# Attention batch: 128-row score stacks, and the next batch's filter and h products in a new place

## The chip, the cores and the metric

The program runs on one core of a Trainium2 chip. The metric is the device time of one execution in microseconds (us). A core has a matrix engine (TensorE, PE in the profile, with its weight loads as PEld), a vector engine (VectorE, DVE), a scalar engine (ScalarE, ACT), GpSimd (POOL) and a queue engine (SyncE, SP) that here only issues transfers. Each engine runs its own instructions in program order and waits on semaphores.

## What is computed

Eight sequences of 750 rows with 256 columns (751 rows after the filter) pass a causal filter of 32 taps with two folded weight matrices (giving h), windowed attention with 16 heads of 16 columns, and a feed-forward layer of 8 experts, of which each row uses two. All of it is fp32.

```python
s = conv(x_pad, kernel)                          # 32 taps per column
h = (s @ Wv.T + bv * sum(decay_w)) @ Wo.T + bo
q, k, v = split(layernorm(h) @ W_qkv)            # 16 heads of 16
scores = q k^T / 4 + mask                        # key j of query i: i-64 < j <= i
h = h + (softmax(scores) @ v) @ W_out
xn2 = layernorm(h)
probs = softmax(xn2 @ router_w.T); top_w, top_idx = top_k(probs, 2)
a = silu(g) * u                                  # g, u: halves of xn2 @ w_in[e] + b_in[e]
out = h + sum over the two experts of top_w * (a @ w_out[e] + b_out[e])
```

## The kernel before

**Stages.** A sequence is a batch, padded to 768 rows (`SP_`, six tiles of 128). Turn t does the head of batch t (everything up to attention) and the tail of batch t-1 (output projection, second norm, routing, scatter of rows to the experts' slots in memory). Turn 0 has no tail and turn 8 no head. After turn 8 a loop runs 104 expert tiles of 128 rows; the change does not touch it.

**A turn on TensorE**, in program order: filter products (`filtered`, L989 to L1000), h products (L1013), transposes of the last batch's attention rows (`attn_t`, L979), their output projection (`proj`, L1013), transposes of the normalised rows (`xn_t`), queries, keys and values (L943), transposes of the second norm's rows (`xn2_t`), twelve first fills of maxima (L1025 and L1028), routing products (L943 into out_bank), and a loop over 24 score blocks m.

**Scores.** Scores are taken for 64 queries against 128 keys of 8 heads at a time. A group of six blocks is a chunk g (two halves of the rows by two sets of 8 heads: four chunks). To keep fp32 accuracy each operand is split into a rounded high part (fp32r) and the rest. For the exponent the row maximum is wanted first, with queries on rows: `block_scores(f)` puts a mask product of 512 columns and four products of 128 columns (one per pair of heads) into a bank, and DVE takes the maxima (L809). `maxima_back(g)` transposes the negated maxima of a chunk (L1038), ACT copies them (L592) and SP lays them out as a row by DMA (`place_maxima`, L374). `scores(m)` then forms the scores again with keys on rows: a mask and maximum product of 512 columns (L1047), then high by high, high by low and low by high (L1051 to L1053), each 512 columns wide over a block-diagonal tile `q_blocks` (8 heads of 16 rows by 8 times 64 columns, zero off the diagonal). `q_blocks` is filled head by head by SP (`place_queries`, L366, eight DMAs per chunk) in three slots for four chunks. ACT takes the exponent (L587), `values(m)` multiplies by v (L1068, eight heads), DVE copies the result (L820), and `out_back` turns it back (L1079).

**Order.** Fills of PSUM go through two rings of three banks, one drained by ACT and one by DVE; ACT_ORDER and DVE_ORDER list the fills of a turn, and `FILL_AT`, `MAXIMA_AT`, `OUT_AT` and `RANK_AT` say after which m of the loop the second half of the maxima, the transposes and the ranks come. A fill waits until the one three before it has been drained. SP and POOL work in order too: POOL issues the loads of x, the powers for the norms and twelve row scatters per turn (L533).

**The expert weights.** `w_in` (4 MB) is loaded by SP after the last batch's scores (L404) into memory that `q_blocks` used. ACT rounds it into a high part (L568), DVE subtracts for the low part (L670); both are split in two around the last batch's routing.

## Time and profile before

| | us |
|---|---|
| median of 3 runs | 1211.2 (1210.56 to 1214.18) |
| the profiled execution | 1217.81 |
| its span | 1216.1 |
| PE busy in the span | 1052.4 (87%) |
| DVE busy | 630.9 (52%) |
| ACT busy | 360.6 (30%) |
| POOL busy | 328.9 (27%) |

PE means that a matrix product was somewhere in the array; the products overlap, so the cost of one in a stream is the distance between the starts of two, not its duration. A row of the timeline gives the start, the busy time, the engine, the line, the operation with what it writes and reads, the count merged into the row, and in brackets the idle time ahead of it with what ended it. The waits view sums such idle time by pairs. The windows view gives the busy time of every engine in a stretch, with the granted clock (1.00 is 2.4 GHz, 0.50 is 1.2 GHz) and the load of the 16 DMA engines.

### The profile page before, as it was taken

What the parts mean: (1) busy time and instruction counts of PE and PEld (TensorE: products, weight loads), DVE (VectorE), ACT (ScalarE), POOL (GpSimd) and SP (SyncE); (2) the same over time, 40 slices, a digit from 0 to 9 for tenths busy, and PEclk for the clock granted to TensorE, in tenths of its full rate; (3) what the DMA queues carried; (4) which work ended last, traced back from release to release, by engine and by line L of the source; (5) the groups of instructions that cost most, each with busy time, mean ns of one, the idle gap of its engine ahead of it and who ended that gap; (6) DMA issues with size and microseconds to landing.
All of it is one profiled execution on the core that took longest, in us unless ns stands there. A gap on an engine that the chain in (4) does not pass through costs nothing. (4 is left out here: it accounts for less than half of the span.)

```text
span 1216.1 us, 23977 instructions
## 1 busy us (share of the span) xinstructions
PE 1052.4 (87%) x8061; PEld 808.9 (67%) x8125; DVE 630.9 (52%) x1655; ACT 360.6 (30%) x733; POOL 328.9 (27%) x287
## 2 busy tenths in 40 slices
PE   4688999999899899899899989985089999999990
PEld 3366776776677677678677667754067777887870
DVE  3743545365265355454536436533656666676650
ACT  4122223223232222222222323222133443443430
POOL 3400100400310310230040031031434555555541
PEclk9689989999899998998999999896589999999995
DMA  2220130140141132123114013119435566666547
GB/s 89 47 47 12 54 64 15 56 114 16 54 104 27 50 81 50 33 82 62 20 61 105 16 54 83 24 47 375 129 66 92 91 95 95 95 96 95 90 71 220
DMA packets 107058, 93.57 MB, mean 77 GB/s; under 512 B 63160, under 2 KB 100160, under 8 KB 106072
## 3 DMA queue, kind: packets, MB, share of 16 engines
q1 hardware_dynamic: 83600, 53.00, 18.1%
q0 software_dynamic: 22016, 37.85, 15.8%
q10 hardware_dynamic: 1360, 1.58, 0.4%
q8 instruction: 57, 0.93, 0.4%
q14 instruction: 25, 0.20, 0.1%
HBM read 37.28 MB, written 42.15 MB: 65 GB/s over the span
## 5 line engine op out<-in xcount | busy, mean ns | idle before, releaser
L533 POOL DMA_INDIRECT x_slots<-xn,slot_now x96 | 96.2, 1002 | 405.0 <-DVE slot_now L764 374.1
L1285 POOL DMA_INDIRECT sums<-y,rows x104 | 161.8, 1556 | 146.0 <-DVE y L1346 111.9
L587 ACT ACTIVATE probs<-act_bank 128x512 f32<-128x512 f32 x192 | 114.7, 597 | 270.6 <-PE act_bank L1053 270.6
L809 DVE TENSOR_REDUCE neg_max<-dve_bank 128x4 f32<-128x512 f32 x192 | 126.4, 689 | 131.9 <-PE dve_bank L1028 131.0
L1028 PE MATMUL dve_bank<-k_high,q_blocks 128*128 128x128 f32 x768 | 137.5, 315 | 0.0
L1051 PE MATMUL act_bank<-q_blocks,k_high 128*128 128x512 f32 x192 | 124.7, 649 | 0.0
L1028 PEld LDWEIGHTS dve_bank<-k_high,q_blocks 128*128 128x128 f32 x768 | 120.3, 199 | 5.6
L1409 PE MATMUL y_bank<-x_h_xn,prod_t 128*128 x416 | 107.9, 383 | 0.0
L1047 PE MATMUL act_bank<-qmask_and_max,query_mask 66*128 66x512 bf16 x192 | 81.9, 427 | 26.5 <-DMA qmask_and_max<-max_t 26.4
L1402 PE MATMUL in_bank<-w_in_high,rows_high 128*128 x208 | 92.6, 445 | 3.7 <-issue 3.4
L820 DVE COPY out_t<-out_bank 128x256 f32<-128x256 f32 x96 | 40.6, 423 | 103.9 <-PE out_bank L1068 103.9
L943 PE MATMUL dve_bank<-xnt,wqkv_sb 128*128 128x384 f32 (+2 forms) x256 | 87.6, 502 | 6.1 <-ACT xnt L581 6.1
L1326 DVE TENSOR_TENSOR hid<-in_bank,biases 128x512 f32<-128x512 f32 x104 | 71.9, 692 | 38.7 <-PE in_bank L1402 38.5
L1402 PE MATMUL in_bank<-w_in_high,rows_low 128*128 x208 | 83.6, 402 | 0.0
L1402 PE MATMUL in_bank<-w_in_low,rows_high 128*128 x208 | 83.4, 401 | 0.0
L1053 PE MATMUL act_bank<-q_blocks,k_low 128*128 128x512 f32 x192 | 83.1, 433 | 0.0
L1052 PE MATMUL act_bank<-q_blocks,k_high 128*128 128x512 f32 x192 | 83.1, 433 | 0.0
L1346 DVE SCALAR_TENSOR_TENSOR y<-biases,rows,y_bank 128x256 f32<-128x256 f32 x104 | 50.0, 480 | 58.4 <-PE y_bank L1409 58.4
L1305 ACT COPY prod_t<-turn_bank 128x256 f32<-128x256 f32 x104 | 38.7, 373 | 138.4 <-PE turn_bank L1428 138.4
L943 PEld LDWEIGHTS dve_bank<-xnt,wqkv_sb 128*128 128x128 f32 x256 | 49.2, 195 | 43.4 <-issue 18.0
L1409 PEld LDWEIGHTS y_bank<-x_h_xn,prod_t 128*128 128x128 f32 x416 | 71.8, 193 | 5.6
L1386 PE MATMUL row_bank<-ident,rows 128*128 128x128 f32 x208 | 40.9, 279 | 34.4 <-DMA rows<-x_slots 34.1
(189 smaller groups left out, 1739.4 us busy)
## 6 DMA issues: line engine op xcount, KB each, us to landing
rows<-x_slots SPq DMA_DIRECT2D x104, 129.0 KB, 2.5
q_blocks<-q_split SPq DMA_DIRECT2D x256, 48.0 KB, 2.4
sums<-h_kept SPq DMA_DIRECT2D x8, 768.0 KB, 3.7
out<-sums SPq DMA_DIRECT2D x8, 736.0 KB
x_h_xn<-in_x POOLq DMA_DIRECT2D x8, 640.0 KB, 5.0
w_in_staged<-in_w_in_t SPq DMA_DIRECT2D x1, 4096.0 KB, 21.5
v_b<-v_a SPq DMA_DIRECT2D x8, 408.0 KB, 3.9
v_b<-v_a SPq DMA_DIRECT2D x8, 340.0 KB, 5.2
```

Of the source, the lines that this page charges most:

```text
L533: pool.indirect_dma_start(out=x_slots, out_offset=bass.IndirectOffsetOnAxis(ap=slot_now[:, k, i:i + 1], axis=0), in_=xn2[:, i, :], in_offs ...
L587: act.activation(probs[:, m % 3, :, :], bank.rearrange("p (h q) -> p h q", h=HC), ACT.Exp).then_inc(act_copied, 1)
L809: dve.tensor_reduce(neg_max[:, g, j * PAIRS:(j + 1) * PAIRS], bank.rearrange("p (a k) -> p a k", a=PAIRS), AX.X, ALU.max, negate=True).the ...
L943: last = pe.matmul(out, stationary(c), moving(c), start=(c == 0), stop=(c == DC - 1))
L1028: last = pe.matmul(bk[:, pair * P:(pair + 1) * P], q_blocks[:, g % SLOTS, 0, j, 2 * pair:2 * pair + 2, :].rearrange("p a q -> p (a q)"), k ...
L1047: pe.matmul(bk, query_mask[:, min(n, 1), :], qmask_and_max[:, g % 2, j * HC * W:(j + 1) * HC * W], start=True, stop=False)
L1051: pe.matmul(bk, k_high[:, c, keys], queries[0], start=False, stop=False)
L1052: pe.matmul(bk, k_high[:, c, keys], queries[1], start=False, stop=False)
L1053: pe.matmul(bk, k_low[:, c, keys], queries[0], start=False, stop=True).then_inc(act_filled, 1)
L1285: pool.indirect_dma_start(out=sums, out_offset=bass.IndirectOffsetOnAxis(ap=rows[:, k, D + 1:D + 2].bitcast(mybir.dt.uint32), axis=0), in_ ...
L1402: last = pe.matmul(in_bank[:, k % 2, :], r[:, k % 2, c, :], w[:, c, bass.ds(e, 1), :], start=(n == 0), stop=(n == len(parts) - 1))
L1409: last = pe.matmul(y_bank[:, k % 2, 0:D], prod_t[:, k % 2, c, :], w_out_sb[:, c, bass.ds(e, 1), :], start=(c == 0), stop=(c == DC - 1))
```

## The change

Queries and keys of one pair of heads now stand on one 128-row stack. `q_stack` holds in rows 0 to 47 the parts high, high, low of the pair's even head, in rows 48 to 95 those of the odd head (each in its own 64 columns, zeros beside it), and in row 127 the negated maxima. `k_stack` holds low, high, high of both heads in the same 96 rows and ones in rows 96 to 127. One product of 128 columns per pair gives the three fp32r products and adds the maximum. `scores(m)` is a mask product (512 columns) and four such products; `block_scores` uses the same stacks without row 127. The bf16 split of the maxima on DVE goes away. ACT writes the high parts twice, and SP fills the stacks: eight DMAs for the keys and 32 for the queries of a turn, in four slots, one DMA per chunk for the maxima.

Filter and h products of batch t+1 move from the start of turn t+1 to turn t, behind the routing products and ahead of the first maxima; batch 0's stand ahead of turn 0. The moments of h are taken there, and its normalised rows are written in the loop (m = 14 to 19). Key products come ahead of query products; two of the six value products come behind `xn2_t`. The constants that POOL writes late (`masks_late`) come behind the copy of h. `w_in` gets the memory of `q_split` and `k_split`, and its load waits for the last placement DMAs instead of the end of the scores.

```diff
-FILL_AT = {1: 12, 2: 13, 3: 14, 4: 15, 5: 16, 6: 17, 11: 18, 12: 19, 13: 20, 14: 21, 15: 22, 16: 23}
-MAXIMA_AT = {8: 2, 17: 3}
+FILL_AT = {m: EARLY_FILLS + m for m in range(2 * STEPS)}
+MAXIMA_AT = {7: 2, 13: 3}
 OUT_AT = {10: 0, 12: 1, 14: 2, 22: 3, 24: 4}
+NORM_AT = 14
...
+                def place_keys(c):
+                    sp.wait_ge(dve_copied, dve_has(t, "key", 2 * c + 1))
+                    for pair in range(PAIRS):
+                        sp.dma_start(k_stack[0:PACK, c, pair, W:KP].bitcast(F32),
+                                     k_split[2 * HD * pair:2 * HD * (pair + 1), c, :, :].bitcast(F32)
+                                     ).then_inc(k_placed[c], 16)
 
                 def place_queries(g):
                     sp.wait_ge(dve_copied, dve_has(t, "query", g))
                     for a in range(HC):
-                        sp.dma_start(q_blocks[a * HD:(a + 1) * HD, g % SLOTS, :, :, a, :].rearrange(
-                                         "p l j q -> p (l j) q").bitcast(F32),
-                                     q_split[a * HD:(a + 1) * HD, g, :, :].rearrange(
-                                         "p l (j q) -> p (l j) q", q=W).bitcast(F32)).then_inc(q_placed[g], 16)
+                        row = PACK // 2 * (a % 2)
+                        sp.dma_start(q_stack[row:row + PACK // 2, g, :, a // 2, a % 2, :].bitcast(F32),
+                                     q_split[a * HD:(a + 1) * HD, g, :, :].bitcast(F32)).then_inc(q_placed[g], 16)
 
                 def place_maxima(g):
                     sp.wait_ge(act_copied, act_has(t, "maxima", g))
-                    for k in range(PARTS):
-                        sp.dma_start(qmask_and_max[W + k:W + k + 1, g % 2, :].rearrange("p (b s) -> p b s", s=P),
-                                     max_t[k * BLKS:(k + 1) * BLKS, g, :]).then_inc(max_placed[g], 16)
+                    sp.dma_start(q_stack[MAX_ROW:P, g, :, :, :, :].rearrange("p j a b q -> p (j a) (b q)").bitcast(F32),
+                                 max_t[:, g, :].bitcast(F32)).then_inc(max_placed[g], 16)
 
                 sp.wait_ge(probs_used, probs_before(t))
-                sp.sem_inc(sp_passed, 1)
+                place_keys(0)
+                place_keys(1)
                 place_queries(0)
                 place_queries(1)
                 sp.wait_ge(act_copied, act_has(t, "value", 2))
                 sp.dma_start(v_b[W:P, :, :, :], v_a[0:W, :, :, :]).then_inc(v_shifted, 16)
                 sp.dma_start(v_b[0:W, 1:NT, :, :], v_a[W:P, 0:NT - 1, :, :]).then_inc(v_shifted, 16)
                 place_queries(2)
-
                 place_maxima(0)
-                place_maxima(1)
-                sp.wait_ge(act_filled, filled_count(ACT_ORDER, ACT_HEAD, t, "scores", STEPS - 1))
-                sp.sem_inc(sp_passed, 1)
                 place_queries(3)
-                place_maxima(2)
-                sp.wait_ge(act_filled, filled_count(ACT_ORDER, ACT_HEAD, t, "scores", 2 * STEPS - 1))
-                sp.sem_inc(sp_passed, 1)
-                place_maxima(3)
-                sp.sem_inc(sp_passed, 1)
+                for g in range(1, CHUNKS):
+                    place_maxima(g)
...
-            sp.wait_ge(probs_used, probs_before(B))
-            sp.wait_ge(scattered[1], (B - 1) * N_SCATTER)
+            for c in range(DC):
+                sp.wait_ge(k_placed[c], B * N_KEYS)
+            for g in range(CHUNKS):
+                sp.wait_ge(q_placed[g], B * N_PLACE)
             sp.dma_start(shared["w_in"], w_in_t.rearrange("(c p) e n -> p c e n", p=P)).then_inc(w_in_loaded, 16)
...
+            def first_rstd(b):
+                pool.wait_ge(var_ready[0], b + 1)
+                pool.tensor_tensor(rstd[:, 0, :], var_eps[:, 0, :], half_neg[:, :], ALU.pow).then_inc(rstd_ready[0], 1)
+                if b + 1 < B:
+
+                    pool.wait_ge(conv_done, b + 1)
+                    load_x(b + 1)
...
+                    if not has_tail:
+                        masks_late()
+                if has_next:
+                    first_rstd(t + 1)
...
+                    for k in range(CHUNKS):
+                        c, half = divmod(k, 2)
+                        act.wait_ge(dve_filled, dve_full(t, "key", k))
+                        act.copy(k_split[:, c, 1:3, half * HALF:(half + 1) * HALF],
+                                 dve_slot(t, "key", k)[:, 0:HALF].unsqueeze(1).to_broadcast([P, 2, HALF])
+                                 ).then_inc(k_rounded, 1)
                     for g in range(CHUNKS):
-                        act.wait_ge(dve_filled, filled_count(DVE_ORDER, DVE_HEAD, t, "query", g))
-                        act.mul(q_split[:, g, 0, :], dve_slot(t, "query", g)[:, 0:HALF], SCALE).then_inc(q_rounded, 1)
-                    for k in range(3):
-                        act.wait_ge(dve_filled, filled_count(DVE_ORDER, DVE_HEAD, t, "key", k))
-                        d, s = thirds(k_high, dve_slot(t, "key", k), W)[k]
-                        act.copy(d, s).then_inc(k_rounded, 1)
-                    for k in range(3):
-                        bank = fill("value", k)
-                        act.copy(v_a[:, 2 * k:2 * k + 2, :, 0:HD],
-                                 bank.rearrange("p (i h d) -> p i h d", i=2, h=H)).then_inc(act_copied, 1)
+                        act.wait_ge(dve_filled, dve_full(t, "query", g))
+                        act.mul(q_split[:, g, 0:2, :],
+                                dve_slot(t, "query", g)[:, 0:HALF].unsqueeze(1).to_broadcast([P, 2, HALF]), SCALE
+                                ).then_inc(q_rounded, 1)
+                    value_rows(0)
+                    value_rows(1)
...
+            def first_moments(b):
+                for k in range(3):
+                    dve.wait_ge(dve_filled, dve_full(b, "h", k))
+                    bank = dve_slot(b, "h", k)
+                    dve.tensor_tensor(h[:, 2 * k:2 * k + 2, :], bank.rearrange("p (i d) -> p i d", i=2),
+                                      bias_h[:, :].unsqueeze(1).to_broadcast([P, 2, D]), ALU.add).then_inc(dve_copied, 1)
+                    dve.wait_ge(dve_copied, dve_has(b, "h", k))
+                    for i in (2 * k, 2 * k + 1):
+                        last = dve.bn_stats(stats[:, 0, i, :], h[:, i, :])
+                head_step(last)
+                dve.sem_inc(dve_passed, 1)
+                for i in range(NT):
+                    last = dve.bn_aggr(moments[:, 0, i, :], stats[:, 0, i, :])
+                head_step(last)
+                dve.tensor_scalar(var_eps[:, 0, :], moments[:, 0, :, 1], EPS, None, ALU.add).then_inc(var_ready[0], 1)
...
-                    if j == STEPS - 1:
-                        dve.wait_ge(dve_copied, dve_has(t, "max", f))
-                        split_maxima(g)
...
+                if has_tail:
+                    shift_logits()
+                if has_next:
+                    dve.wait_ge(h_copied, t + 1)
+                    first_moments(t + 1)
                 for f in range(EARLY_FILLS):
                     row_maxima(f)
...
+                    if has_next and NORM_AT <= m < NORM_AT + NT:
+                        if m == NORM_AT:
+                            dve.wait_ge(rstd_ready[0], t + 2)
+                        norm_row(h, xn, 0, m - NORM_AT)
...
-                        pe.wait_ge(max_placed[g], (t + 1) * N_MAX)
-                    bk = act_open("scores", m)
-                    pe.matmul(bk, query_mask[:, min(n, 1), :], qmask_and_max[:, g % 2, j * HC * W:(j + 1) * HC * W],
-                              start=True, stop=False)
-                    keys = slice(n * W, n * W + P)
-                    queries = [q_blocks[:, g % SLOTS, part, j, :, :].rearrange("p a q -> p (a q)") for part in range(2)]
-                    pe.matmul(bk, k_high[:, c, keys], queries[0], start=False, stop=False)
-                    pe.matmul(bk, k_high[:, c, keys], queries[1], start=False, stop=False)
-                    pe.matmul(bk, k_low[:, c, keys], queries[0], start=False, stop=True).then_inc(act_filled, 1)
+                        pe.wait_ge(max_placed[g], (t + 1) * 16)
+                    bk = act_open(t, "scores", m)
+                    pe.matmul(bk, query_mask[:, min(n, 1), :], query_pick[:, :, :].rearrange("p a q -> p (a q)"),
+                              start=True, stop=False, skip_group_check=True)
+                    for pair in range(PAIRS):
+                        last = pe.matmul(bk[:, pair * P:(pair + 1) * P], k_stack[:, c, pair, n * W:n * W + P],
+                                         q_stack[:, g, j, pair, :, :].rearrange("p a q -> p (a q)"),
+                                         start=False, stop=(pair == PAIRS - 1), skip_group_check=True)
+                    last.then_inc(act_filled, 1)
...
-                if has_head:
-                    filtered()
-
-                    row_products("h", st, "filtered", mix_w, conv_done)
...
+
+                if has_tail:
+                    pe.wait_ge(act_copied, act_has(t, "xn2_t", 2))
+                    for i in range(NT):
+                        route(i)
+                if has_next:
+                    filtered(t + 1)
+                    row_products(t + 1, "h", st, "filtered", mix_w, conv_done)
```

TensorE before, in a turn with head and tail, from the start of the turn to the first fills of maxima (L989 to L1000 filter, the first L1013 h, L979 transposes, L943 into dve_bank queries and keys):

```order
L1000 MATMUL act_bank<-band,x_h_xn 128x160
L1000 MATMUL act_bank<-band,x_h_xn 128x128
L1013 MATMUL dve_bank<-mix_w,st 128x256 x12
L979 MATMUL act_bank<-ident,attn_rows 128x128 x12
L1013 MATMUL dve_bank<-wout_sb,xnt 128x256 x12
L979 MATMUL act_bank<-ident,x_h_xn 128x128 x12
L943 MATMUL dve_bank<-xnt,wqkv_sb 128x384 x8
L943 MATMUL dve_bank<-xnt,wqkv_sb 128x512 x4
L943 MATMUL dve_bank<-xnt,wqkv_sb 128x256 x4
L943 MATMUL act_bank<-wqkv_sb,xnt 128x256 x12
L979 MATMUL act_bank<-ident,xn 128x128 x12
L1025 MATMUL dve_bank<-key_mask,query_pick 128x512
```

In this order the turn opens with filter and h, and the first fills follow straight on the last transposes.

TensorE after, the same stretch of a turn, from the last transposes of the turn before (L1095) to the routing products (L1003 into out_bank):

```order
L1084 MATMUL out_bank<-probs,v_a 17x64 x8
L1095 MATMUL dve_bank<-ident,out_t 128x128 x4
L1032 MATMUL act_bank<-ident,attn_rows 128x128 x12
L992 MATMUL dve_bank<-wout_sb,xnt 128x256 x12
L1032 MATMUL act_bank<-ident,x_h_xn 128x128 x12
L1003 MATMUL dve_bank<-xnt,wqkv_sb 128x384 x16
L1003 MATMUL act_bank<-wqkv_sb,xnt 128x256 x8
L1032 MATMUL act_bank<-ident,xn2 128x128 x12
L1003 MATMUL act_bank<-wqkv_sb,xnt 128x256 x4
L1003 MATMUL out_bank<-rt_sb,st 128x8 x12
L968 MATMUL act_bank<-band,x_h_xn 128x160 x3
```

The transposes of the attention rows now follow straight on the last `out_back`, all routing products come ahead of the fills, and filter and h (L968 onward) stand between them.

DVE before, in the same turn, from the second norm's rows (L706) to the second chunk of the first maxima; between two chunks the three instructions that split the maxima:

```order
L706 TENSOR_SCALAR xn<-h_kept,moments,rstd 128x256 x6
L809 TENSOR_REDUCE neg_max<-dve_bank 128x4 x6
L710 CAST max_parts<-neg_max 128x24
L711 TENSOR_TENSOR max_rest<-neg_max,max_parts 128x24
L713 CAST max_parts<-max_rest 128x24
```

Here nothing of the next batch stands ahead of the first maxima.

DVE after, the last of the three h fills of batch t+1 (L701) and what follows up to the loop:

```order
L701 TENSOR_TENSOR x_h_xn<-dve_bank,bias_h 128x512
L705 BN_STATS stats<-x_h_xn 128x6 x2
L709 BN_AGGR moments<-stats 128x2 x6
L711 TENSOR_SCALAR var_eps<-moments 128x6
L826 TENSOR_REDUCE neg_max<-dve_bank 128x4 x15
```

The moments of the next batch's h moved ahead of the first maxima (fifteen in the row, since three of the loop follow the twelve without anything between), and the split of the maxima is gone.

## Rows read from the trace of the kernel before

**Rows 1.** Windows: window, length, busy us of PE, PEld, DVE, ACT, POOL, clock, DMA.

```profile
128.20:227.10 98.90, 93.10 (x827) 70.34 (x834) 48.89 (x149) 27.28 (x51) 14.75 (x15) 0.95 0.22 52
128.23:136.93 8.70, 8.70 (x55) 8.03 (x54) 2.14 (x5) 1.76 (x3) 0.00 (x0) 1.00 0.00 0
146.29:163.26 16.97, 16.97 (x69) 12.01 (x70) 8.94 (x27) 6.07 (x12) 2.82 (x2) 1.00 0.46 105
```

**Rows 2.** Waits of PE: total us, times, longest.

```profile
PE act_bank L1047 <- DMA qmask_and_max<-max_t: 26.4, 9, 3.0
```

**Rows 3.** Timeline of PE late in batch 0's loop: start, busy, engine, line.

```profile
120.76 0.39 PE L1047 MATMUL act_bank<-qmask_and_max,query_mask 66*128 66x512 bf16 x1
...
121.77 0.42 PE L1068 MATMUL out_bank<-probs,v_a 128*17 128x64 f32 x16
122.12 0.39 PE L1047 MATMUL act_bank<-qmask_and_max,query_mask 66*128 66x512 bf16 x1
```

**Rows 4.** Timeline of PE in batch 1's first fills of maxima.

```profile
163.84 0.39 PE L1025 MATMUL dve_bank<-key_mask,query_pick 128*128 128x512 bf16 x1
...
164.47 0.39 PE L1025 MATMUL dve_bank<-key_mask,query_pick 128*128 128x512 bf16 x1
```

**Rows 5.** Timeline of PE at the last chunk of batch 0.

```profile
111.93 0.22 PE L1038 MATMUL act_bank<-ident_b,max_parts 128*48 128x128 bf16 x1 [0.24 <-DVE max_parts L713]
115.19 0.39 PE L1047 MATMUL act_bank<-qmask_and_max,query_mask 66*128 66x512 bf16 x1 [3.04 <-DMA qmask_and_max<-max_t]
```

**Rows 6.** Windows: first fills, start of the loop, last chunk, last turn's transposes.

```profile
163.26:171.03 7.77, 7.77 (x61) 7.28 (x61) 6.88 (x14) 1.15 (x3) 0.00 (x0) 1.00 0.62 132
174.69:182.00 7.31, 7.31 (x36) 4.84 (x38) 1.25 (x4) 2.04 (x4) 0.00 (x0) 0.56 0.01 2
214.00:219.00 5.00, 4.96 (x44) 3.04 (x44) 0.42 (x1) 1.20 (x2) 3.86 (x4) 0.66 0.31 109
819.30:823.00 3.70, 3.68 (x15) 3.27 (x16) 0.00 (x0) 1.76 (x3) 3.39 (x5) 0.54 0.39 116
```

**Rows 7.** Timeline of DVE in batch 0: h, its norm, first maxima.

```profile
23.59 0.69 DVE L769 TENSOR_TENSOR x_h_xn<-dve_bank,bias_h 128x512 f32<-128x512 f32 x1 [1.04 <-PE dve_bank L1013]
24.32 2.06 DVE L694 BATCH_NORM_STATS2 stats<-x_h_xn 128x6 f32<-128x256 f32 x6
...
28.72 14.91 DVE L706 TENSOR_SCALAR x_h_xn<-x_h_xn,moments,rstd 128x256 f32<-128x256 f32 x6 [1.49 <-POOL rstd L503]
...
64.88 3.82 DVE L809 TENSOR_REDUCE neg_max<-dve_bank 128x4 f32<-128x512 f32 x6 [4.41 <-PE dve_bank L1028]
```

**Rows 8.** Timeline of PE at the last turn's start.

```profile
819.32 2.75 PE L979 MATMUL act_bank<-ident,attn_rows 128*128 128x128 f32 x12 [0.81 <-DVE attn_rows L826]
```

**Rows 9.** Timeline of POOL: late constants of batch 0, and a scatter.

```profile
30.19 5.24 POOL L465 MEMSET qmask_and_max<- 64x6144 bf16 x1
...
803.69 1.05 POOL L533 DMA_INDIRECT x_slots<-xn,slot_now  x1 [50.52 <-DVE slot_now L764]
```

**Rows 10.** Timeline of all engines from the last turn's weight load on.

```profile
823.57 0.38 SPq L404 DMA_DIRECT2D w_in_staged<-in_w_in_t  x1
...
837.30 5.29 PE L943 MATMUL out_bank<-rt_sb,st 128*128 128x8 f32 x24 [0.68 <-ACT st L581]
845.11 2.94 ACT L568 CAST w_in_high<-w_in_staged 128x1024 fp32r<-128x1024 f32 x3 [7.86 <-DMA w_in_staged<-in_w_in_t]
...
849.60 0.20 DVE L717 COPY logits<-out_bank 128x48 f32<-128x48 f32 x1
```

**Rows 11.** Timeline of SP: two chunks' query placement of batch 1.

```profile
149.79 10.50 SPq L366 DMA_DIRECT2D q_blocks<-q_split  x16
```

**Rows 12.** Windows: query placement alone, and the busiest stretch of the DMA engines.

```profile
150.50:160.00 9.50, 9.50 (x36) 6.51 (x35) 4.90 (x11) 3.29 (x6) 0.23 (x1) 1.00 0.44 71
823.50:845.00 21.50, 12.69 (x57) 11.00 (x55) 7.38 (x26) 1.76 (x3) 1.36 (x1) 0.72 0.99 410
```

**Rows 13.** DMA issues: count, KB each, median us to landing.

```profile
q_blocks<-q_split SPq DMA_DIRECT2D x256, 48.0 KB, 2.4
```

More of the change, by code:

```diff
@@ L703, in norm_rows @@
[L703 to L713 removed]
+                        last = dve.bn_aggr(moments[:, 1, i, :], stats[:, 1, i, :])
```

544 lines of the change are left out of this document (266 added, 278 removed).

## The prediction

> **What bounds the kernel now.** I read the windows first. A turn in the middle takes 98.9 us and PE is busy for 93.1 of them, DVE for 48.9, ACT for 27.3 [rows 1], so a turn is as long as PE's own stream and its few waits. The same view gives two lengths that the change moves: filter and h products together, 8.70 us, and the stretch of queries, keys, values and the `xn2_t` transposes, 16.97 us. Next the waits of PE: the largest within the batches is the mask product of the scores waiting for the maxima's DMA, 26.4 us in nine times [rows 2]. Then PE's timeline for the price of a step. Late in the loop, where a step is scores and values alone, two mask products start 122.12 - 120.76 = 1.36 us apart, of which the values take 122.12 - 121.77 = 0.35 [rows 3]; a score block costs 1.01. A fill of the first maxima costs 164.47 - 163.84 = 0.63 [rows 4]. At the last chunk PE transposes the maxima at 111.93 and starts the scores at 115.19, 3.04 us of it idle [rows 5]. Last the clock: the first fills run at 1.00 (2.4 GHz), but the start of the loop at 0.56 on average, the stretch behind the last chunk's wait at 0.66, and the start of the last turn at 0.54 [rows 6]. There 1.2 GHz holds for a part of the stretch, after routing products or idle gaps. At full clock these stretches would be 7.31 x 0.44 = 3.2, 5.0 x 0.34 = 1.7 and 3.7 x 0.46 = 1.7 us shorter.
>
> **The change, part by part.** All sums are against one profiled execution, whose time lies 0.5% above the median of the three runs; differences are carried over to the median unscaled.
>
> *Scores.* A score block becomes one mask product of 512 columns and four products of 128 columns over 128 rows. That is the make-up of a fill, so I price it at 0.63. Its bounds are 0.63 and the present 1.01; I take 0.63 because the fills are the same shapes in the same data type, in a run of 7.77 us at full clock [rows 6]. Per block 0.38, for 8 x 24 blocks **-73.0 us**. ACT and DVE have room: both are idle for half of a turn or more [rows 1].
>
> *The last chunk's wait.* The transposition of its maxima now stands at m = 13, five blocks ahead of their use at m = 18. Five steps of 0.63 + 0.35 are 4.9 us, more than the 3.26 from transposition to use [rows 5]. So 8 x 3.04 = **-24.3**, and the low clock behind it goes too, 8 x 1.7 = **-13.6**. What is late next there is DVE's copies of the values' output, as in the transposes at the end of a turn, unchanged.
>
> *Moments ahead of the first maxima.* DVE now has to finish the norm's moments before it takes the first maximum. From the last h fill to the end of the moments it needed 28.72 - 1.49 - 23.59 = 3.64 us [rows 7]; the change puts four of the six statistics earlier, 4 x 2.06 / 6 = 1.37, which leaves 2.3. PE can run three fills ahead and then goes at DVE's pace, 3.82 / 6 = 0.64 per maximum. Twelve of them end 2.3 + 7.6 = 9.9 us after the h products, then the second transposition and the first scores, about 10.3. Before, fills to loop took 174.69 - 163.26 = 11.43, in which up to 3.2 of routing hid DVE's lag; now routing stands ahead: 3.2 + 10.3 - 11.4, about 2 us more. Its bounds are 0 (DVE catches up) and 3.6 (nothing overlaps). Seven batches have a next one: **+14**. The three instructions that split the maxima go, off the path. The 3.2 us of low clock follow routing wherever it stands; I leave them as they are, bounds -3.2 and +3.2 a turn.
>
> *Filter and h moved.* The products cost the same in the new place. What they covered is bare: the last attention rows on DVE. The last turn shows it, where no filter stands between: 0.81 us of waiting [rows 8] and the stretch at 0.54 clock, 1.7 [rows 6]. Seven more turns begin so: 7 x 2.5 = **+17.6**. It can be as low as 0.8 a turn if the clock stays.
>
> *Batch 0.* Its six normalised rows take 14.91 us on DVE [rows 7] while POOL writes late constants beside them, among them a 5.24 us fill [rows 9]. They move behind, and the two largest go. Undisturbed rows are some 2 us, and POOL still copies h and makes masks there, so of 12.9 us I take **-10** (bounds -7 and -13).
>
> *Expert weights.* In the last turn the routing products end at 837.30 + 5.29 = 842.59, but the logits are read at 849.60, since ACT and DVE first split weights that landed only at 845.11, 21.5 us after their load [rows 10]. Now the load starts some ten blocks before the end of the last batch, so splitting can follow ACT's copies at 837.3 and ends (2.94 for ACT, about one third more for DVE) before 842.6: **-7.0**, bounds 0 and -9. Everything behind, up to the expert loop, shifts.
>
> *Placement.* SP issues 40 DMAs a turn in place of 32, at 10.50 / 16 = 0.66 each [rows 11]. A query DMA has 288 pieces of 256 bytes where it had 192; the nearest row has 71 GB/s at a share of 0.44, so 161 GB/s at most [rows 12], which is 3.7 us for a chunk's 590 KB, less than the issue of eight, 5.3. Keys come in pieces of 3 KB; 2.36 MB at the 410 GB/s of the busiest stretch are 5.8. A DMA lands 2.4 us after its issue [rows 13]. With some 5 us to the first drained keys, sixteen DMAs end at 5 + 10.5 + 2.4 = 18 us after the first key product; the first fills come 16.97 + 3.2 + 8.7 = 28.9 after it. So I cost it at nothing. If an issue grows with the pieces, 1.5 x 0.66 = 0.98, the 40th lands at 5 + 39.2 + 1.2 for the values + 2.4 = 47.8, and it is used at m = 6, at 28.9 + 10.3 + 6 x (0.98 + 0.63) = 48.9: still nothing. The last batch lacks the 8.7 us of cover; a wait of a few us there is in the range.
>
> The Trainium skill speaks against this part: its page SBUF — State Buffer, section "Door 1: The DMA port swizzle", says that a transfer's rate depends on how many of 16 ports its partitions reach, measured as 104 GB/s from 16 partitions and 189 from 32. As an estimate by that page, eight key DMAs would take 12.5 us instead of 5.8 and a chunk's queries 5.7, which still fits except in the last batch, some 5 us more in the sum. No row here shows such a limit.
>
> Sum: -73.0 - 24.3 - 13.6 + 14 + 17.6 - 10 - 7.0 = **-96.3**. 1211.2 - 96.3 = **1115 us** (a profiled execution would show some 1121).
>
> **Rivals.**
> A. *Placement is not covered.* If a DMA costs p on SP or in the queues, the 40th lands at 8.6 + 40 p and is due at 48.9. For it speaks that pieces grew 1.5 times and bytes threefold with the keys; against it the rows above. At p = 1.15 the wait is 5.7 us a turn, 46 in all: 1161. Break-even lies at p = 1.3 (8 x 11.7 = 94).
> B. *The same mechanism, slower than before.* Above p = 1.3 the placement sets the turn; at p = 1.6 the wait is 23.7 us a turn: 1305. It needs 2.4 times the issue time of now.
> C. *The blocks get no shorter*, so the change doesn't do what it says: four products with four weight loads cost what three wide ones did, 1.01. Then -73.0 is missing: 1188. The fills speak against it.
> D. *The score stream runs at 1.2 GHz.* A loop is 24 x 0.98 + 12 x 0.63 = 31 us; at half clock 8 x 31 more: 1364. The fills at 1.00 speak against it.
> E. *POOL holds up the normalised rows.* Rows of x normalised on DVE now fall at m = 14 to 19, beside POOL's scatters of 1.05 us each [rows 9]. In batch 0 DVE's rows stretched from some 2 to 14.91 us beside POOL's long instructions. Three rows held for one scatter each cost 3 x 1.05 in seven turns, 22 us if nothing absorbs it: 1137. The Trainium skill's SBUF — State Buffer, "Who interferes with whom", states this as a rule: GpSimd and a VectorE instruction in a two-port mode lock each other out for a whole instruction; batch 0's 14.91 agrees.
> F. *More is gained:* the clock holds through the new order (8 x 3.2 = 25) and DVE's lag is hidden (14): 1076.
>
> **How the numbers follow.** Forecast (1095 to 1135) 0.57, A 0.12, B 0.03, C 0.06, D 0.02, E 0.10, F 0.10. The range 1076 to 1150 takes in the forecast, E, F and the mild half of A, some 0.82. A run of this kernel can tell about 0.3% from no change; faster by more is 0.94 (all but B, D and the hard end of A), within it 0.01, slower 0.05.
>
> **What would show it.** In the changed trace two mask products late in the loop should stand 0.98 us apart; if 1.36, C. The wait of the mask products for the maxima's DMA should be nearly gone. The first key-mask product of a turn should wait for no DMA; if it or the first fill of the fourth chunk waits for `q_stack`, A or B. The twelve first maxima should run at DVE's pace, with the loop 10 to 11 us after h. The `attn_t` transposes should show 0.8 us of waiting and a low clock in every turn. The logits of the last turn should follow the routing products at once. A prediction by PE's steps is wrong as a whole if DVE's rows or SP's queue, not PE, end the waits in the loop.

## The result: half of the forecast gain

The changed kernel takes 1172.3 us as the median of four runs (1160.54 to 1181.53), beside 1212.1 for the kernel before. Two of the four, 1180.55 and 1181.53, ran at a lower mean clock (0.88 beside 0.90) and stand outside the ratio; the other two, 1160.54 and 1164.13, give 0.959 (95% interval 0.955 to 0.963). The forecast was 1115 with a range of 1076 to 1150, so it was wrong: some 50 us of gain by the two runs in the ratio where 96 were expected.

The profiled execution took 1160.54, with a span of 1158.8. From the first `attn_t` product of one turn to that of the next, in both timelines:

| stretch | before | after | change | forecast |
|---|---|---|---|---|
| start to turn 1's `attn_t` | 136.93 | 122.14 | -14.8 | -21.9 |
| turn 1 | 98.84 | 94.21 | -4.6 | -9.4 |
| turns 2 to 6, mean | 98.49 | 88.37 | -10.1 | -9.4 |
| turn 7 | 91.10 | 104.95 | +13.9 | -11.4 |
| last turn to the end | 396.8 | 395.6 | -1.2 | -7.0 |

The forecast column is the forecast's sum taken apart by turn (a middle turn: -9.1 for 24 blocks, -4.7 at the last chunk, +2.0, +2.5). Five turns came out as forecast; four other places miss 7 + 5 + 25 + 6 us. Three of the four show one thing. Windows of the changed kernel over the loops of turns 0, 1, 3 and 7 (window, length, busy us of PE, PEld, DVE, ACT, POOL, clock, DMA share, GB/s), then two from first fill to loop, of turn 7 and of turn 1:

```profile
72.49:122.14 49.65, 47.72 (x590) 40.08 (x591) 19.23 (x43) 14.80 (x26) 0.00 (x0) 0.74 0.06 11
177.82:216.35 38.53, 36.54 (x603) 31.06 (x603) 22.73 (x76) 15.06 (x27) 6.11 (x7) 1.00 0.14 34
...
353.59:392.06 38.47, 36.54 (x603) 31.06 (x603) 22.72 (x76) 15.06 (x27) 6.07 (x7) 0.99 0.17 39
...
706.74:763.15 56.41, 54.48 (x603) 45.68 (x601) 21.29 (x71) 15.06 (x27) 5.86 (x6) 0.65 0.28 96
...
691.05:706.74 15.69, 14.90 (x63) 13.58 (x64) 8.30 (x12) 0.25 (x1) 0.00 (x0) 0.50 0.75 134
...
162.71:177.82 15.11, 12.94 (x63) 11.77 (x62) 10.25 (x22) 0.25 (x1) 2.81 (x3) 0.66 0.51 103
```

The same products take 38.5 us in six loops and 49.7 and 56.4 in the other two, where the granted clock averages 0.74 and 0.65. PE isn't idle there (47.7 of 49.7 us busy); for a large part of these loops it runs at 1.2 GHz. Its timeline in turn 0 shows how that begins and what a step costs at either clock (start, busy, operation, idle time ahead and its releaser); the last row is the fourth fill of turn 1:

```profile
69.22 0.28 PE L1055 MATMUL act_bank<-ident,neg_max 128*24 128x128 f32 x1 [0.79 <-DVE neg_max L826]
72.49 0.59 PE L1063 MATMUL act_bank<-query_pick,query_mask 128*128 128x512 bf16 x1 [2.99 <-issue]
...
79.11 0.61 PE L1042 MATMUL dve_bank<-key_mask,query_pick 128*128 128x512 bf16 x1
...
82.16 0.61 PE L1042 MATMUL dve_bank<-key_mask,query_pick 128*128 128x512 bf16 x1
...
109.28 0.39 PE L1063 MATMUL act_bank<-query_pick,query_mask 128*128 128x512 bf16 x1
...
109.99 0.42 PE L1084 MATMUL out_bank<-probs,v_b 128*17 128x64 f32 x16
110.34 0.39 PE L1063 MATMUL act_bank<-query_pick,query_mask 128*128 128x512 bf16 x1
...
166.13 0.44 PE L1042 MATMUL dve_bank<-key_mask,query_pick 128*128 128x512 bf16 x1 [1.39 <-DVE neg_max L826]
```

PE waits 2.99 us ahead of the loop; a step with a fill then takes 82.16 - 79.11 = 3.05 us, against 1.69 in turn 1, until about 98. Late in the loop, at full clock, a step is 110.34 - 109.28 = 1.06 ([rows 3] had 1.36, the forecast 0.98). In turn 7 the idle time stands ahead of the first fill, and the low clock lasts from there to about 746, through fills and more than half of the loop. In turn 1 it begins behind a wait of 1.39 us for the moments, at the fourth fill, and is over when the loop begins; the same wait in turn 3 is 1.18 us, and the clock stays at 1.00. The waits in turns 0 and 7 are for SP's placement: in turn 0 the maxima's DMA leaves SP behind eight query DMAs, in turn 7 chunk 0's queries land just ahead of 691.05:

```profile
61.09 7.15 SPq L376 DMA_DIRECT2D q_stack<-q_split  x8
68.28 0.90 SPq L381 DMA_DIRECT2D q_stack<-max_t  x1
69.22 5.25 SPq L376 DMA_DIRECT2D q_stack<-q_split  x8
...
681.98 12.21 SPq L376 DMA_DIRECT2D q_stack<-q_split  x16
...
691.05 0.59 PE L1042 MATMUL dve_bank<-key_mask,query_pick 128*128 128x512 bf16 x1 [2.67 <-issue]
```

The rest of the turn, by windows: turn 3 as a whole, its stretch from first fill to loop, its filter products behind routing, and its `attn_t` transposes.

```profile
302.97:392.06 89.09, 84.42 (x856) 71.36 (x857) 46.87 (x137) 30.19 (x52) 17.54 (x18) 0.96 0.43 99
...
343.57:353.59 10.02, 8.06 (x64) 7.46 (x62) 9.42 (x22) 0.25 (x1) 2.88 (x3) 1.00 0.60 128
333.13:338.39 5.26, 5.26 (x31) 5.26 (x30) 0.62 (x3) 1.17 (x2) 0.00 (x0) 0.68 0.72 112
302.97:305.70 2.73, 2.73 (x12) 2.44 (x13) 0.00 (x0) 1.17 (x2) 1.73 (x2) 0.50 0.14 48
```

The fourth place is the last turn; its timeline, all engines:

```profile
748.84 0.38 SPq L407 DMA_DIRECT2D w_in_staged<-in_w_in_t  x1
...
763.15 2.36 PE L1032 MATMUL act_bank<-ident,attn_rows 128*128 128x128 f32 x12 [0.81 <-DVE attn_rows L840]
...
765.62 0.19 POOL L527 COPY xn<-best 128x6 f32<-128x6 f32 x1 [4.74 <-DMA x_slots<-xn,slot_now]
...
781.85 2.03 DVE L714 TENSOR_SCALAR xn<-h_kept,moments,rstd 128x256 f32<-128x256 f32 x6 [6.18 <-DMA x_slots<-xn,slot_now]
782.41 3.06 PE L1032 MATMUL act_bank<-ident,xn 128*128 128x128 f32 x12 [10.75 <-DVE xn L714]
...
791.48 0.21 DVE L737 COPY logits<-out_bank 128x48 f32<-128x48 f32 x1 [0.91 <-PE out_bank L1003]
```

The logits come 28.33 us after the turn's first product, 30.28 before (849.60 - 819.32, [rows 8, 10]): 2.0 gained instead of 7.0. The weights are there in time, but DVE may not write the new normalised rows before the last batch's twelve row scatters have read the old ones, and those were issued behind a 4 MB load. POOL waits 4.74 us for the first six to land, and of the other six, issued from 766.63 on, five land after 2.7 to 3.0 us and the last, issued at 772.96 among other large transfers, after 8.8: this one ends DVE's wait of 6.18.

### The profile page after: what moved, and what is told of

It reads as the page before. It is cut to its first block and busy times, and to the rows that moved or that the text cites. A ratio compares the mean times of both kernels' runs of the same rounds, so it can differ in the third digit from the quotient of the medians.

```text
span 1158.8 us, 24377 instructions
## 1 busy us (share of the span) xinstructions
PE 1015.6 (88%) x8316; PEld 842.8 (73%) x8317; DVE 609.1 (53%) x1565; ACT 383.6 (33%) x741; POOL 316.9 (27%) x282
## 5 line engine op out<-in xcount | busy, mean ns | idle before, releaser
L1046 PE MATMUL dve_bank<-k_stack,q_stack 127*128 127x128 f32 x768 | 157.8, 345 | 0.0
L1066 PE MATMUL act_bank<-q_stack,k_stack 128*128 128x128 f32 x768 | 155.7, 328 | 0.0
L1046 PEld LDWEIGHTS dve_bank<-k_stack,q_stack 127*128 127x128 f32 x768 | 136.9, 224 | 8.6
L1066 PEld LDWEIGHTS act_bank<-q_stack,k_stack 128*128 128x128 f32 x768 | 128.7, 210 | 7.2
L1042 PE MATMUL dve_bank<-key_mask,query_pick 128*128 128x512 bf16 x192 | 84.6, 441 | 11.1 <-DVE neg_max L826 8.4
L1335 DVE TENSOR_TENSOR hid<-in_bank,biases 128x512 f32<-128x512 f32 x104 | 71.9, 692 | 38.2 <-PE in_bank L1411 38.0
L1003 PE MATMUL dve_bank<-xnt,wqkv_sb 128*128 128x384 f32 x256 | 86.3, 496 | 6.1 <-ACT xnt L585 6.1
L1063 PE MATMUL act_bank<-query_pick,query_mask 128*128 128x512 bf16 x192 | 80.2, 418 | 3.0 <-issue 3.0
L1003 PEld LDWEIGHTS dve_bank<-xnt,wqkv_sb 128*128 128x128 f32 x256 | 48.8, 193 | 40.8 <-ACT xnt L585 8.2
L1395 PEld LDWEIGHTS row_bank<-ident,rows 128*128 128x128 f32 x208 | 29.5, 144 | 47.8 <-issue 32.4
```

The lines of the kernel that those rows point to most:

```text
L1003: last = pe.matmul(out, stationary(c), moving(c), start=(c == 0), stop=(c == DC - 1))
L1042: pe.matmul(bk, query_pick[:, 0:2, :].rearrange("p a q -> p (a q)"), key_mask[:, min(n, 1), :, :].rearrange("p a k -> p (a k)"), start=Tru ...
L1046: last = pe.matmul(bk[:, pair * P:(pair + 1) * P], q_stack[0:MAX_ROW, g, j, pair, :, :].rearrange("p a q -> p (a q)"), k_stack[0:MAX_ROW, ...
L1063: pe.matmul(bk, query_mask[:, min(n, 1), :], query_pick[:, :, :].rearrange("p a q -> p (a q)"), start=True, stop=False, skip_group_check=True)
L1066: last = pe.matmul(bk[:, pair * P:(pair + 1) * P], k_stack[:, c, pair, n * W:n * W + P], q_stack[:, g, j, pair, :, :].rearrange("p a q -> ...
L1395: last = pe.transpose(row_bank[:, k % 2, c * P:(c + 1) * P], rows[:, k, c * P:(c + 1) * P], ident[:, :])
```

## The experiments

**The theory:** the score stream of stacked blocks keeps the full clock but doesn't regain it for a long time; idle time just ahead of fills or loop decides which of the two a loop gets. **Rivals:** the clock falls in turns 0 and 7 for a reason of their own; the gap costs its own length; the low clock lasts a fixed time.

**Filling the two gaps** with products of 512 columns into `out_bank`, which nobody reads at that moment (`warm(n)` issues n of them).

```diff
+                    if not has_next and f == 0:
+                        warm(12)
+                    if not has_next and f == STEPS:
+                        warm(8)
...
+                if not has_tail:
+                    pe.wait_ge(out_copied, 2)
+                    warm(13)
```

> Theory: the gain that is missing lies in turns 0 and 7, where PE stands idle for 3.0 us ahead of the loop and for 2.7 us ahead of the first fills (it waits for the placement's DMAs) and then runs a long stretch at a granted clock of 0.50, about 25 us in turn 0 and about 55 us in turn 7, of which half is lost. This kernel lets PE run 13 and 12 products of 512 columns into a bank that nobody reads at that moment while it waits, and 8 more ahead of the seventh fill of turn 7. The waits themselves stay. If idleness is what lets the clock fall, both stretches run at 1.00: some 12 us less in turn 0 and some 27 less in turn 7, so about 1121 us (1115 to 1130). Rival: the clock falls in these two turns whatever PE does in the gap (the 128-column products, or something in turns without a neighbour); then 1160 to 1166.

Times ran from 1132 to 1167, median 1144, ratio 0.936 (0.931 to 0.941); even the shortest is longer than the 1115 to 1130 expected. The profile is of the longest; windows of its loops in turns 0, 1, 2 and 7:

```profile
73.60:111.76 38.16, 36.23 (x591) 30.75 (x591) 19.23 (x43) 14.81 (x26) 0.00 (x0) 1.00 0.08 13
164.17:218.24 54.07, 52.08 (x604) 43.78 (x602) 23.09 (x76) 15.06 (x27) 6.11 (x7) 0.68 0.10 24
267.27:320.93 53.66, 51.73 (x603) 43.47 (x603) 23.09 (x76) 14.80 (x26) 6.07 (x7) 0.69 0.11 26
...
723.37:769.78 46.41, 44.43 (x602) 37.42 (x602) 20.89 (x71) 14.80 (x26) 5.85 (x6) 0.82 0.37 121
```

Turn 0's loop is cured as expected. Turn 7's fills and half of its loop are; a 2.00 us wait for its maxima's DMA now stands ahead of it. Turns 1 and 2, at 1.00 in the profile above, fell in this one. So the theory holds for the gaps that were filled, and the expectation that two turns are all of it was wrong: other loops are at risk too. Turn 1's fall began in its first fills, not at the loop, ahead of which PE didn't wait.

**Taking issue time from SP.** POOL issues the four key DMAs of the second half.

```diff
-                place_keys(1)
...
+                    for pair in range(PAIRS):
+                        pool.dma_start(k_stack[0:PACK, c, pair, W:KP].bitcast(F32),
...
```

> POOL issues the four key DMAs of the second half instead of SP; nothing else changes. Theory: what PE waits for in the two gaps is SP's issue, 1.13 us for a key DMA and 0.70 to 0.89 for a query DMA, one behind the other. With 4.5 us taken from SP's queue, chunk 0's queries of turn 7 land at about 686.4, ahead of the first fill at 688.4, and in turn 0 the maxima's DMA is issued at about 66.9 instead of 68.3 and is not queued behind query data, so both gaps shrink below 1 us and the clock holds: 1117 to 1130 us. Rival: the transfers are bound by the DMA engines (share near 1.0 in these stretches), then the gaps stay at 2 to 3 us and the time at 1155 to 1166.

1159.6 us: no gain that matters. The gaps shrank only to 2.31 and 1.75 us. SP's rows and PE's first fill in turn 7, and a window beside them:

```profile
681.06 16.74 SPq L376 DMA_DIRECT2D q_stack<-q_split  x16
...
694.33 0.58 PE L1055 MATMUL dve_bank<-key_mask,query_pick 128*128 128x512 bf16 x1 [1.75 <-issue]
...
684.00:688.00 4.00, 4.00 (x26) 3.52 (x24) 2.50 (x7) 1.95 (x5) 0.97 (x1) 1.00 1.05 262
```

A query DMA's issue went from 12.21 / 16 = 0.76 to 1.05 us while the DMA engines are at a share of 1.05. In the changed kernel chunk 3's eight queries of turn 0, with as many pieces and less in flight, took 5.25 / 8 = 0.66 each. So issuing was slower where more was in flight, which fits the rival's limit. Both loops stayed low (56.5 and 53.9), so a gap of 1.75 is enough.

**A gap where there was none,** ahead of the loops of turns 3 and 5; the first lines are POOL's, the last PE's.

```diff
+                if t in (3, 5):
+                    pool.wait_ge(act_copied, act_has(t, "maxima", 1))
+                    pool.dma_start(band_dram[0:128], band_dram[256:384]).then_inc(held, 16)
...
+                if t in (3, 5):
+                    pe.wait_ge(held, 16 if t == 3 else 32)
```

> PE is held ahead of the loop in turns 3 and 5 until a small DMA lands that POOL issues when the second maxima are copied, some 3 us each; these two loops run at 1.00 in the changed kernel. Theory: a gap of this length ahead of this stream lets the clock fall and the stream doesn't bring it back for 25 us and more: each of the two turns grows by 3 plus 10 to 25 us, 1160 becomes 1185 to 1215. Rival: the gap costs its own length, 1166 to 1168.

The median is 1204.4 (1182 to 1214); the profile is of the longest. Windows of the loops of turns 2 to 6:

```profile
270.38:308.85 38.47, 36.54 (x603) 31.06 (x603) 22.71 (x76) 15.07 (x27) 6.08 (x7) 1.00 0.17 38
361.73:416.07 54.34, 52.41 (x603) 43.98 (x603) 23.11 (x76) 14.81 (x26) 6.09 (x7) 0.67 0.08 21
464.74:518.50 53.76, 51.83 (x603) 43.48 (x603) 23.10 (x76) 14.81 (x26) 5.88 (x6) 0.68 0.11 27
569.78:624.20 54.42, 52.49 (x602) 44.01 (x603) 23.10 (x76) 14.81 (x26) 5.92 (x6) 0.67 0.07 21
673.78:712.25 38.47, 36.54 (x603) 31.07 (x603) 22.72 (x76) 15.07 (x27) 6.07 (x7) 1.00 0.17 39
```

The held gaps were 3.13 and 3.20 us; in this execution each cost that and another 16 us of loop. Turn 4, between them, wasn't held and fell too, behind a wait of 0.59 for its maxima. The rival is out. The shortest run, though, is only some 22 us above the change's 1160.5, room for the two holds and one low loop, an estimate from these figures: a hold may not have let the clock fall each time.

**The same hold in the kernel before,** with POOL's DMA behind the routing products.

```diff
+                if t in (3, 5):
+                    pool.wait_ge(routed, t)
...
```

> The kernel before the change with the same hold as in the gap kernel: in turns 3 and 5 PE waits ahead of the loop for a small DMA that POOL issues when the routing products are done, some 3 us. Theory: the old loop, with three products of 512 columns in each block, brings the clock back within 7 us, so each hold costs its own length and at most another 3.6: 1217 to 1226 us beside 1212. Rival: any loop behind such a gap stays at 0.50, so the make-up of the products has no part in it: 2 x (3 + 12 to 18), 1240 to 1255.

1219.4 us, ratio 1.005 (1.003 to 1.007) for two holds of 2.19 us. PE's first product of the loop in turn 3, and windows of that loop's start and rest:

```profile
373.29 0.61 PE L1051 MATMUL act_bank<-qmask_and_max,query_mask 66*128 66x512 bf16 x1 [2.19 <-DMA band_dram<-band_dram]
...
373.29:380.60 7.31, 7.31 (x40) 5.17 (x42) 1.03 (x2) 1.79 (x3) 0.00 (x0) 0.66 0.01 2
380.60:424.98 44.38, 40.23 (x535) 27.37 (x538) 20.19 (x73) 12.89 (x23) 9.48 (x11) 0.96 0.14 36
```

The old loop falls as well and is back after two or three steps; it takes 51.7 us, as unheld loops do (51.1 to 52.4). What differs is the make-up of a block, beside its mask product three of 512 columns there and four of 128 here, and the place of the fills, at m = 1 to 6 and 11 to 16 there and 0 to 11 here; this run doesn't separate the two.

**Dense products behind the gaps.**

```diff
                         pe.wait_ge(max_placed[g], (t + 1) * 16)
+                        if g == 0 and not has_tail:
+                            pe.wait_ge(out_copied, 2)
+                            warm(12)
```

and the same ahead of turn 7's first fill.

> The two gaps stay as they are, idle; behind them, ahead of the first product of the loop in turn 0 and of the first fill in turn 7, PE runs 12 products of 512 columns. Theory, second part: what keeps the clock low for 25 and 55 us is the make-up of the stream (products of 128 columns over full rows, each with its own weight load); a dense run of wide products brings the clock back at once. Then the two stretches run at 1.00 after some 4 us of added products each: 1160 - 12 - 27 + 8 = about 1129 (1122 to 1140). Rival: the clock stays low for its time whatever runs: 1165 to 1172.

1142.7 us, ratio 0.935 (0.932 to 0.938). Turn 0's added products and the first of the loop, then the loops of turns 0, 1 and 7:

```profile
74.37 5.28 PE L1056 MATMUL out_bank<-query_pick 128*128 128x512 bf16 x12 [3.58 <-issue]
79.45 0.63 PE L1074 MATMUL act_bank<-query_pick,query_mask 128*128 128x512 bf16 x1
...
79.45:117.88 38.43, 36.50 (x591) 30.96 (x590) 19.23 (x43) 14.81 (x26) 0.00 (x0) 0.99 0.01 3
173.80:223.87 50.07, 48.09 (x604) 40.45 (x602) 23.00 (x76) 15.06 (x27) 6.11 (x7) 0.74 0.10 26
...
713.60:752.08 38.48, 36.55 (x603) 31.08 (x602) 20.89 (x71) 15.06 (x27) 5.86 (x6) 1.00 0.45 146
```

The gap is the longest of all runs (3.58 us), the twelve products run at half clock (5.08 / 12 = 0.42 each), and the loop behind them is at 1.00. So the low clock is not a fixed time. Turn 1, untouched, was low this time: 106.0 us beside 94.2, more than half of what parts the profiled execution (1149.9) from the expected 1129.

**Routing back ahead of the loop.** The routing products change their place, and with them the steps of DVE and ACT on their results. In this kernel filter's copies have overwritten the rows that routing reads, so it routes by other numbers; the products are the same in number and shape.

```diff
...
                 maxima_back(1)
+                if has_tail:
+                    pe.wait_ge(act_copied, act_has(t, "xn2_t", 2))
+                    for i in range(NT):
+                        route(i)
```

> Undoes one part of the order: the routing products (24 of 8 columns) stand between the first fills and the loop again, as in the kernel before; filter and h products stay ahead of the fills. Theory: in the kernel before the clock fell there in each turn and came back after about 7 us, since the loop's products were 512 columns wide; the stacked loop doesn't bring it back, so the loops of turns 1 to 6 take 50 to 57 us instead of 38.5: 1160 + 6 x (12 to 18) = 1230 to 1265. The new order is then what makes the stacks pay at all. Rival: the stacked loop recovers as the old one did, 3 us a turn: 1165 to 1180.

1241.7 us, ratio 1.024 (1.021 to 1.027): slower than the kernel before. All eight loops take 49 to 55 us; the worst and the best of them:

```profile
375.72:430.50 54.78, 52.85 (x594) 44.37 (x603) 23.73 (x79) 15.05 (x27) 6.07 (x7) 0.67 0.09 23
...
685.21:734.41 49.20, 47.27 (x594) 39.83 (x604) 23.44 (x79) 15.05 (x27) 6.06 (x7) 0.76 0.08 22
```

With the routing products straight ahead of the loop, the stacks lose more than they bring.

**No idle time at all.** Groups like those above ahead of each wait near fills and loop: 5 at the fourth fill, 3 at the second `maxima_back`, 3 and 3 at the loop's end, those of the two gaps, and 9 ahead of turn 7's loop.

```diff
+                    if has_next and f == RING:
+                        warm(5)
...
+                warm(3)
                 maxima_back(1)
...
+                idle = act_open(t + 1, "attn_t", 0)
+                warm(3, idle)
                 out_back(NT - 1)
+                warm(3, idle)
```

> Products of 512 columns stand ahead of every wait of PE around the first fills and the loop's ends, each group about as long as the wait it covers: 5 ahead of the fourth fill (the wait for the moments, 1.17 us), 3 ahead of the second transposition of maxima (0.79), 3 and 3 at the loop's end ahead of the last out_back and of the attn_t transposes (0.79 and 0.81), and in turns 0 and 7 the ones that filled the two gaps, with 9 more ahead of turn 7's loop. Theory: loops run either all at 1.00 (38.5 us) or mostly at 0.50 (50 to 57 us), and which of the two is decided by idle time just ahead of them, down to gaps of about 1 us. With no idle time left all eight loops take 38.5 and the attn_t transposes run at 1.00: 1160 - 11 (turn 0) - 7 (turn 1) - 6 (turns 2 to 6) - 21 (turn 7) = about 1115 us (1108 to 1125). Rival: idle time isn't what decides, and one or two loops still run low: 1130 to 1160.

1125.8 us (1123.4 to 1137.0), ratio 0.931 (0.925 to 0.936). All eight loops take 38.2 to 38.5 us at 1.00, here those of turns 0, 1 and 7:

```profile
73.72:111.88 38.16, 37.48 (x586) 31.22 (x597) 19.25 (x43) 14.81 (x26) 0.00 (x0) 1.00 0.09 15
162.36:200.90 38.54, 37.79 (x598) 31.54 (x608) 22.72 (x76) 14.81 (x26) 5.92 (x6) 1.00 0.16 37
686.67:725.14 38.47, 37.78 (x598) 31.53 (x608) 20.90 (x71) 14.81 (x26) 5.85 (x6) 1.00 0.44 143
```

It is 111.9 us to turn 1's `attn_t`, 89.0 for turn 1 and 84.2 for turn 7: in the profiled execution the first three places of the table are made good. Turns 2 to 6 gained next to nothing (88.0 each), so the expected 1115 was missed, and one run of 1137.0 beside three of 1123 to 1127 suggests that a loop can still fall.

**The split load.**

```diff
+            for e0, e1, loaded in ((0, SPLIT_EARLY, w_in_loaded), (SPLIT_EARLY, E, w_in_late)):
+                sp.dma_start(shared["w_in"][:, :, e0:e1, :], ...).then_inc(loaded, 16)
+                for k in range(K):
+                    sp.wait_ge(scattered[k], (B - 1) * N_SCATTER)
...
```

> The load of the expert weights in two: the first three experts where the load stands now, the other five behind the last batch's row scatters. Theory: the 7.0 us that the early load should have brought in the last turn shrank to 2.0 because the scatters' DMAs are queued behind 4 MB, and DVE must not write the last batch's normalised rows before the scatters have read the old ones (6.2 us of waiting on DVE, 10.8 on PE). Then that wait goes and the logits are read 23 to 24 us after the last turn's first attn_t product instead of 28.3: about 5 us less. Rival: the scatters are late for a reason of their own (POOL issues them at 1 us each) and nothing changes.

The time of this single run, 1182.5, says nothing (loops 2 and 3 were low as well); the last turn does. It begins at 791.99:

```profile
806.10 2.03 DVE L719 TENSOR_SCALAR xn<-h_kept,moments,rstd 128x256 f32<-128x256 f32 x6 [1.58 <-POOL rstd L511]
...
814.73 0.20 DVE L742 COPY logits<-out_bank 128x48 f32<-128x48 f32 x1
```

The wait for the scatters is gone (the last six land after 2.7 to 3.1 us each) and the logits come after 22.7 us instead of 28.3: 5.6 us, as the theory said.

**Moments behind the first maxima.**

```diff
-                    first_moments(t + 1)
+                    first_h(t + 1)
                 for f in range(EARLY_FILLS):
                     row_maxima(f)
+                if has_next:
+                    first_moments(t + 1)
...
```

> DVE takes the statistics of the next batch's h behind the twelve first maxima instead of ahead of them. Theory: the 1.17 us wait at the fourth fill goes, but little is gained, because the maxima's DMA is late next: from the first fill to the loop 9.0 to 9.4 us instead of 10.0, with a wait of 0.4 to 0.8 for that DMA at the loop's start, so 4 to 7 us over seven turns where no loop's clock changes. Rival: the whole lag of about 2 us is given back, 8.0 to 8.4 us from first fill to loop.

1145.6 in one run. From first fill to loop it is 8.7 us, not 10.02, in turns 1 to 6, and no wait for the maxima's DMA takes the place. My expectation of that wait was wrong; the length lies between its 9.0 and the rival's 8.4.

**All that helped:** the last three diffs together, without the five products at the fourth fill.

> A version meant to beat both: the statistics of the next batch's h behind the first maxima, the expert weights loaded in two parts, and products of 512 columns ahead of PE's waits as in the fill-all kernel, without those that covered the wait for the moments (that wait is gone). From the runs so far: first attn_t product at about 110.5 us (fill-all had 111.9, the late moments take 1.4 off turn 0), six turns of 85.1 (late moments), a last turn with a head of 84.2 (fill-all), 22.7 us to the logits (split load), 366.5 from there to the end: 110.5 + 510.6 + 84.2 + 22.7 + 366.5 = 1094.5 us of span, 1097 as a time, all eight loops at 38.5. If one loop falls to 0.50 it is 1113, if two, 1128. Rival: the maxima's DMA, which the late moments bring closer to its use, becomes a wait ahead of some loops and lets their clock fall: above 1113.

1101.5 us (1100.8 to 1105.0), ratio 0.908 (0.906 to 0.910), against 0.959 for the change as it was made. All eight loops run at 1.00, though turn 7's stands behind a wait of 1.10 us for the maxima's DMA, as the rival had it; the first and the last:

```profile
73.74:111.91 38.17, 37.48 (x587) 31.23 (x597) 19.23 (x43) 14.81 (x26) 2.43 (x3) 1.00 0.18 38
...
670.99:709.47 38.48, 37.79 (x598) 31.54 (x609) 20.90 (x71) 14.81 (x26) 5.85 (x6) 1.00 0.28 79
```

## Why the prediction was wrong, point by point

- **The clock: the step that failed.** The working took the low clock as local stretches of fixed price, "I leave them as they are, bounds -3.2 and +3.2 a turn". Those 3.2 us came from [rows 6], where the old loop, with its wide products, is back after 7 us. The same change takes these products out of the loop. Rival D had the mechanism, half clock in the stream, but as all loops or none, and was put at 0.02 because "the fills at 1.00 speak against it". Fills that run at 1.00 show that the stream can hold the clock, not that it regains it. The theory above says it the same way, but too strongly: the low loops do regain it, late (last section). In the profiled run this cost 49.7 - 38.2 = 11.5 us in turn 0's loop, 56.4 - 38.5 = 17.9 in turn 7's, 15.1 - 10.0 = 5.1 in turn 1's fills and 15.7 - 8.8 = 6.9 in turn 7's (8.8 is that stretch behind the dense products): 41 us. The three places lack 7 + 5 + 25 = 37 in the table; gains beside the working, such as batch 0's below, cover the rest.
- **Placement at nothing.** True in turns 1 to 6. In turns 0 and 7 it costs 3.0 and 2.7 us directly, though the kernel before waited 2.06 at that place in turn 0; the text allowed "a wait of a few us" in the last batch. A key DMA took 9.03 / 8 = 1.13 us to issue where 0.66 was used. The sign named for A and B came in turn 7 alone, where the first fill waited for chunk 0's queries. Rival A's time, 1161, is right by accident: it put 46 us into the waits themselves, which hold 6.
- **Scores, -73.** A block ahead of a fill costs 0.62 (1.24 for the first two of turn 1's loop), as priced; ahead of the values it costs 109.99 - 109.28 = 0.71. So 0.30 instead of 0.38 is saved there, for nearly all of 192 blocks: some 15 us mis-sized. It didn't show in turns 2 to 6 because the 3.2 us of low clock at the loop's start went: filter and h pay for it with about 1.7 (5.26 at 0.68 against 3.6 in turn 2).
- **Last chunk, -24.3 and -13.6:** right; no mask product waits for the maxima within a loop.
- **Moments, +14:** right in kind and nearly in size; 10.02 us from h to loop where 10.3 were forecast, and putting them late gives back 1.3 a turn.
- **Attention transposes, +17.6:** the wait is 0.81 in each turn, the low clock comes in five of seven turns and costs about 1 (2.73 and 5.55 us to `xn_t` against 1.99 and 5.25 in turn 2): some 11.
- **Batch 0, -10:** the queries and keys start at 33.46 instead of 45.56, -12.1.
- **Expert weights, -7:** -2.0; the transfers it was moved ahead of, POOL's scatters, weren't costed.
- **Rival E** didn't come: DVE's rows in the loop take 0.40 each beside POOL's scatters.

The signs by which the text wanted to be judged did show half of it (the 1.06 us step, transposes at half clock, logits late); none of them asked for the clock inside the loop.

## What to carry to other kernels

Price a stream at the clock it will be granted: look what stood ahead of it, and whether its own products have ever brought the clock back in a trace, since a faster form that holds the clock but is slow to regain it can turn a small wait ahead of it into a loss over most of its length. When a load is moved earlier, list the transfers that now queue behind it and who waits for those. Idle time that can't be removed can be filled with products nobody reads; here that and two small moves more than doubled the gain (50 to 112 us).

## What the runs showed of the hardware

The granted clock stayed at 0.50 for some 25 us (turn 0) and 55 (turn 7) with PE busy nearly all the time, in a stream of 128-column products with a weight load each, and twelve products of 512 columns brought it back. Gaps of 0.59 to 3.2 us straight ahead of the loop were followed by a low loop; waits of 0.29 to 0.53 (the kernel without idle time) and 1.10 (the last version) behind dense products were not, nor was the wait of 1.18 in turn 3's fills. Idle time makes the fall likely and doesn't settle it.

No loop stayed low to its end. In the changed kernel and the runs with filled gaps, POOL's keys, added gaps and dense products there are 13 low loops; in ten the clock came back after 12 to 15 of the 24 blocks, when the twelve fills in the loop were done or all but one, in three after 7 or 9. So it is the part of the loop with fills that was slow to regain it; why, no run shows. The Trainium skill, TensorE: Matmul & The Clock Gate, section "HAM oscillation — how this bites in real kernels", says that idle time between groups of products puts the clock back and that each restart is paid anew; the falls agree, though the waits of its example are longer than most of those here, and the price here isn't a restart, it is most of the loop. What in the stream keeps the clock down, its width, its weight loads or the values' 17-column products, these runs don't separate. Turns 1 to 3 are the same in the changed kernel and in the one with the split load, and yet turns 2 and 3 run their loops at 1.00 in the one profile and at half clock in the other; such differences would explain why times of one kernel spread by 35 us with two gaps filled and by 4 in the last version.
